# Separate constant semaphores, reordered norms and modulation blocks, and squares on ScalarE in a transformer layer

### Which function is being tuned?

```python
mod = (silu(c) @ wmod).reshape(4, 6, 1, 2048)
sa, ca, ga, sb, cb, gb = mod[:, 0], ..., mod[:, 5]      # ga, gb clamped away from 0
h = layernorm(x) * (1 + ca) + sa
q, k, v = h @ Wq.T + bq, h @ Wk.T + bk, h @ Wv.T + bv   # 16 / 8 / 8 heads of 128
q, k = rope(q), rope(k)
qp, kp = feat(q), feat(k)      # y = z / max(|z|, 1e-6); [sin(y @ R.T), cos(y @ R.T)] / sqrt(128)
kv  = einsum('bhsf,bhsd->bsfd', kp, v)                  # sum over heads, per position
out = einsum('bhsf,bsfd->bhsd', qp, kv)
x = x + ga * (out @ Wo.T + bo)
h = layernorm(x) * (1 + cb) + sb
x = x + gb * (top2_experts(h) + shared_expert(h))
```

### What was edited?

The input vector of the modulation and the identity matrix get semaphores of their own, and the other seven constants are loaded behind the input tiles and waited for by VectorE after the norms. GpSimd issues its first weight load once two input tiles have landed. Five norms, not two, are transposed ahead of the first modulation column, and the rest ahead of the second. The squares move from VectorE to ScalarE. The feature of a step precedes the reciprocal of the norms on VectorE. The 16 rows are computed at steps 1, 4, ..., 46, the gates' rows first, and the seventh projection block has its own place in `r3b`. The first projection waits for the affine results in quarters.

```diff
-MODS = [4, 5, 6, 7, 0, 1, 2, 3] + list(range(8, 24))
-MOD_STEP = {}
-for _i in range(8):
-    MOD_STEP[8 * (_i // 2) + (2, 5)[_i % 2]] = 8 + _i
-for _i in range(6):
-    MOD_STEP[32 + 8 * (_i // 3) + (1, 4, 6)[_i % 3]] = 16 + _i
-MOD_STEP[50] = 22
-MOD_STEP[53] = 23
+MODS = [4, 5, 6, 7, 0, 1, 2, 3, 8, 9, 10, 11, 20, 21, 22, 23] + list(range(12, 20))
+MOD_STEP = {1 + 3 * _i: 8 + _i for _i in range(16)}
...
+        slot_q[6] = r3b[:, 8192:16384]
-        wo_blk = [slot_s[0], slot_s[1], R2[:, 0:8192], r4b[:, 4096:12288]]
+        wo_blk = [slot_s[1], slot_s[0], R2[:, 0:8192], r4b[:, 4096:12288]]
-                  (slot_s[0], ld_s[0], 12), (slot_s[1], ld_s[1], 14)]
+                  (slot_q[6], ld_q[6], 1), (slot_s[0], ld_s[0], 13)]
...
 sync_prog:
-            s.dma_start(scolf[:], dram["crowp"]).then_inc(const_sp, 16)
+            s.dma_start(scolf[:], dram["crowp"]).then_inc(scol_ld, 16)
             for t in range(8):
                 s.dma_start(rsf[:, t * 2048:(t + 1) * 2048],
                             dram["xin"][t * 128:(t + 1) * 128, :]).then_inc(x_ld[t], 16)
                 if t == 0:
-                    s.dma_start(identf[:], dram["ident"]).then_inc(const_sp, 16)
+                    s.dma_start(identf[:], dram["ident"]).then_inc(ident_ld, 16)
-                    (rt three times, num, bqc, bkc, ebias)
+            (rt three times, num, bqc, bkc, ebias)
...
 gpsimd_prog:
+            g.wait_ge(x_ld[1], 16)
             load_mod(g, 0)
             load_mod(g, 1)
...
-            for i in range(2, 7):
+            for i in range(2, 8):
                 load_mod(g, i)
             g.wait_ge(ln_tr, 8)
             load_blk(g, 0)
-            for i in (7, 8, 9):
-                load_mod(g, i)
+            load_mod(g, 8)
             g.wait_ge(ln_tr, 16)
             load_blk(g, 1)
-            for i in (10, 11):
+            for i in (9, 10, 11):
                 load_mod(g, i)
             g.wait_ge(u_mm, 8)
             load_blk(g, 2)
-            for i in (12, 13):
+            load_mod(g, 12)
+            g.wait_ge(aff_a, 8)
+            g.wait_ge(aff_v, 8)
+            load_blk(g, 6)
+            for i in (13, 14):
                 load_mod(g, i)
...
-            for i in (19, 20, 21):
+            for i in (20, 21, 22, 23):
                 load_mod(g, i)
-            g.wait_ge(mod_mm, 21)
-            load_blk(g, 6)
-            for i in (22, 23):
-                load_mod(g, i)
+            g.wait_ge(mod_mm, 23)
+            load_blk(g, 7)
             g.wait_ge(mod_mm, 24)
-            load_blk(g, 7)
-            g.wait_ge(u_mm, 56)
             load_wo(g, 0)
...
 pe_proj:
-                t.wait_ge(aff_a, 8)
-                t.wait_ge(aff_v, 8)
+                t.wait_ge(col_v, col_ops(7))
...
+                if p == 0 and ic % 4 == 0:
+                    t.wait_ge(aff_a, ic // 2 + 2)
+                    t.wait_ge(aff_v, ic // 2 + 2)
...
 pe_wo: the wait for the bias row moves from ahead of the first matmul to ahead of its bias matmul
 tensor_prog:
-            t.wait_ge(const_sp, 16 * 9)
+            t.wait_ge(ident_ld, 16)
             t.wait_ge(scol_done, 1)
-            for i in range(4):
-                pe_ln(t, 2 * i)
-                pe_ln(t, 2 * i + 1)
-                pe_mod_col(t, i)
-            for i in range(4, 8):
+            for i in range(5):
+                pe_ln(t, i)
+            pe_mod_col(t, 0)
+            for i in range(5, 8):
+                pe_ln(t, i)
+            for i in range(1, 8):
                 pe_mod_col(t, i)
...
 act_proj:
             s.activation(qb[n % 2], P[p % 2], AF.Identity, bias=col).then_inc(u_ev, 1)
+            s.wait_ge(u_ev, p + 1)
+            if n >= 2:
+                s.wait_ge(n2_mm, n - 1)
+            s.activation(sq[n % 2], qb[n % 2], AF.Square).then_inc(sq_a, 1)
...
 scalar_prog:
-            s.wait_ge(const_sp, 16 * 9)
+            s.wait_ge(scol_ld, 16)
...
 dve_unit:
-            v.tensor_mul(sq[n % 2], qb[n % 2], qb[n % 2]).then_inc(u_q, 1)
...
 vector_prog:
-            v.wait_ge(const_sp, 16 * 9)
+            dve_ln(v, 0)
+            for i in range(1, 8):
+                if i == 6:
+                    v.wait_ge(ident_ld, 16)
+                    dve_col(v, 0)
+                dve_ln(v, i)
+                dve_xt(v, i - 1)
+            dve_xt(v, 7)
+            v.wait_ge(const_sp, 16 * 7)
             (rc, rs, onesr, invhl and phase are set, as before)
...
+                if qk_unit(p - 6) is not None:
+                    dve_feat(v, qk_unit(p - 6))
                 n = qk_unit(p - 1)
                 if n is not None and n % 4 == 3:
                     dve_inverse(v, n // 4)
-                if qk_unit(p - 6) is not None:
-                    dve_feat(v, qk_unit(p - 6))
```

More of the change, by code:

```diff
@@ L299, in _build @@
         const_sp = sem("const_sp")
+        scol_ld = sem("scol_ld")
+        ident_ld = sem("ident_ld")
+        sq_a = sem("sq_a")
         const_pool = sem("const_pool")
@@ L303, in _build @@
         ld_s = [sem("ld_s0"), sem("ld_s1")]
-        ld_q = {2: sem("ld_q2"), 3: sem("ld_q3"), 5: sem("ld_q5")}
-        ld_wo = [ld_s[0], ld_s[1], sem("ld_wo2"), sem("ld_wo3")]
+        ld_q = {2: sem("ld_q2"), 3: sem("ld_q3"), 5: sem("ld_q5"), 6: sem("ld_q6")}
+        ld_wo = [ld_s[1], ld_s[0], sem("ld_wo2"), sem("ld_wo3")]
         bo_ld = sem("bo_ld")
@@ L422, in _build @@
         mrow = modr[0:1, :]
-        sgn = r3b[0:1, 8192:8704]
+        sgn = r3b[0:1, 0:512]
         rtf = [modr[:, 0:64], modr[:, 64:128]]
@@ L488, in _build @@
                   (slot_q[5], ld_q[5], 1), (slot_q[3], ld_q[3], 3),
-                  (slot_s[0], ld_s[0], 12), (slot_s[1], ld_s[1], 14)]
+                  (slot_q[6], ld_q[6], 1), (slot_s[0], ld_s[0], 13)]
         def mod_at(i):
-            if i < 22:
-                return i % 2, i // 2 + 1
-            return 1, i - 10
+            return i % 2, i // 2 + 1
         def feat_of(n):
@@ L511, in sync_prog @@
                 if t == 0:
-                    s.dma_start(identf[:], dram["ident"]).then_inc(const_sp, 16)
[L513 to L519, removed]
+                    s.dma_start(identf[:], dram["ident"]).then_inc(ident_ld, 16)
+            s.dma_start(rtf[0], dram["rt"]).then_inc(const_sp, 16)
+            s.dma_start(rtf[1][0:64], dram["rt"][64:128, :]).then_inc(const_sp, 16)
+            s.dma_start(rtf[1][64:128], dram["rt"][0:64, :]).then_inc(const_sp, 16)
+            s.dma_start(numb[:], dram["num"]).then_inc(const_sp, 16)
+            s.dma_start(bqc[:], dram["bqc"]).then_inc(const_sp, 16)
+            s.dma_start(bkc[:], dram["bkc"]).then_inc(const_sp, 16)
+            s.dma_start(ebc, dram["ebias"].broadcast_to([128, 8])).then_inc(const_sp, 16)
             for p in range(STEPS):
@@ L600, in load_mod @@
             half, _ = mod_at(i)
-            if i >= 22:
-                g.wait_ge(mod_mm, i)
-            elif i >= 2:
+            if i >= 2:
                 g.wait_ge(mod_mm, i - 1)
@@ L663, in gpsimd_prog @@
             load_blk(g, 3)
-            for i in (14, 15):
+            for i in (15, 16):
                 load_mod(g, i)
@@ L667, in gpsimd_prog @@
             load_blk(g, 4)
-            for i in (16, 17, 18):
+            for i in (17, 18, 19):
                 load_mod(g, i)
@@ L671, in gpsimd_prog @@
             load_blk(g, 5)
-            for i in (19, 20, 21):
+            for i in (20, 21, 22, 23):
                 load_mod(g, i)
-            g.wait_ge(mod_mm, 21)
-            load_blk(g, 6)
-            for i in (22, 23):
-                load_mod(g, i)
+            g.wait_ge(mod_mm, 23)
+            load_blk(g, 7)
             g.wait_ge(mod_mm, 24)
-            load_blk(g, 7)
-            g.wait_ge(u_mm, 56)
             load_wo(g, 0)
-            g.wait_ge(u_q, 3 * 48)
+            g.wait_ge(u_q, 2 * 48)
             g.dma_start(bo_row, dram["bo"]).then_inc(bo_ld, 16)
@@ L884, in pe_norm2 @@
             u, b = n % 4, n // 4
-            t.wait_ge(u_q, 3 * n + 3)
+            t.wait_ge(sq_a, n + 1)
             if u == 0 and b:
@@ L900, in pe_feat @@
                 t.wait_ge(f_v, 3 * n - 2)
+            t.wait_ge(u_q, 2 * n + 2)
             t.matmul(P[3], rc, qc[n % 7], start=True, stop=False)
@@ L906, in pe_wo @@
             if w < 16 and tile == 0:
-                t.wait_ge(ld_wo[ob], 16 * (13, 15, 1, 1)[ob])
+                t.wait_ge(ld_wo[ob], 16 * (13, 14, 1, 1)[ob])
             if w == 0:
-                t.wait_ge(bo_ld, 16)
                 t.wait_ge(o_ev, 16)
@@ L925, in pe_wo @@
                     pe_pending(t, STEPS + w, j // 5)
+            if w == 0:
+                t.wait_ge(bo_ld, 16)
             t.matmul(bank, onesr[0:1], bo_row[:, ob * 512:(ob + 1) * 512],
@@ L1178, in act_proj @@
             if n >= 2:
-                s.wait_ge(u_q, 3 * n - 3)
+                s.wait_ge(u_q, 2 * n - 2)
             col = bkc[:, n // 2:n // 2 + 1] if n < 16 else bqc[:, n // 2 - 8:n // 2 - 7]
```

(8 more changed lines are left out.)

### Where does the old version spend its time?

One profiled execution on the slowest core, in us unless ns is written; L12 is line 12 of the kernel. 1 busy time (PEld: TensorE's weight loads), 2 busy tenths in 40 slices (PEclk: granted clock), 3 DMA queues, 4 the chain that ended last, 5 costly groups with the idle time before them and its releaser, 6 DMA issues.

```text
span 2028.6 us, 26487 instructions; the slowest of 8 cores (1984.4 to 2028.6 us)
## 1 busy us (share of the span) xinstructions
PE 1384.8 (68%) x7818; PEld 744.0 (37%) x7818; DVE 604.8 (30%) x1134; ACT 381.5 (19%) x632; POOL 287.1 (14%) x370
## 2 busy tenths in 40 slices
PE   0645888998756885739979587878877827624480
PEld 0422322333222332314435465656666603211230
DVE  1622665530444543441035011011011002130333
ACT  0411333320133222211024121111121100000000
POOL 1000000000000224431030111101111000121123
PEclk9867989999877987869999688989888959766785
DMA  9799876479933534259876677778977799999997
GB/s 198 156 145 170 147 135 118 91 123 179 135 63 99 109 108 142 83 137 172 168 211 235 125 117 132 134 136 151 159 129 133 128 167 228 165 272 172 281 263 228
DMA packets 82477, 316.74 MB, mean 156 GB/s; under 512 B 18464, under 2 KB 18720, under 8 KB 68016
## 3 DMA queue, kind: packets, MB, share of 16 engines
q0 software_dynamic: 41008, 218.26, 60.8%
q1 hardware_dynamic: 32128, 80.00, 12.7%
q10 hardware_dynamic: 9216, 16.78, 3.0%
HBM read 448.81 MB, written 55.61 MB: 249 GB/s over the span
## 4 chain that ended last, share of the span: by engine, by line
PE 38%; DMA 34%; DVE 10%; issue 7%; another core or an unknown queue 4%; ACT 4%; POOL 2%; DVEq 0%; SPq 0%; ACTq 0%; POOLq 0%
DMA ring<-wup 10%; PE pb L1081 9%; PE pb L874 6%; PE pb L958 5%; DMA AW<-wmod 5%; DMA w2r<-wdn 4%; PE pb L922 4%; DMA yd<-RS 3%; PE pb L816 3%; PE pb L1111 2%; PE pb L1056 2%; DMA few<-ebias 2%; DVE invhl L1413 2%; DMA out<-AW 2%
## 5 line engine op out<-in xcount | busy, mean ns | idle before, releaser
L1081 PE MATMUL pb<-ring,RS 128*128 x2048 | 292.0, 287 | 68.5 <-DVE rowsA L1651 41.8
L1081 PEld LDWEIGHTS pb<-ring,RS 128*128 128x128 bf16 x2048 | 205.2, 101 | 129.3 <-issue 83.0
L1111 PE MATMUL pb<-w2r,R 128*128 x512 | 127.3, 412 | 138.0 <-DMA w2r<-wdn 103.7
L1081 PE MATMUL pb<-ring,AW 128*128 x896 | 135.6, 290 | 25.4 <-DVE rowsA L1651 14.3
L1111 PEld LDWEIGHTS pb<-w2r,R 128*128 128x128 bf16 x512 | 53.2, 104 | 211.8 <-issue 160.3
L874 PE MATMUL pb<-R,RS 128*128 128x512 bf16 x512 | 124.3, 399 | 4.3 <-ACT R L1157 4.3
L714 POOL DMA_DIRECT2D ring<-wup x128 | 67.9, 539 | 384.0 <-PE pb L1081 382.6
L1663 DVE TENSOR_TENSOR RS<-pb,AW 128x512 f32<-128x512 f32 x92 | 61.4, 687 | 194.7 <-DMA AW<-dmod 90.9
L958 PE MATMUL pb<-RS,AW 128*128 128x512 bf16 x512 | 112.3, 382 | 9.8 <-DMA AW<-sw1i 6.5
L1081 PEld LDWEIGHTS pb<-ring,AW 128*128 128x128 bf16 x896 | 92.2, 103 | 49.0 <-issue 33.7
L739 POOL DMA_INDIRECT AW<-yd,posI x64 | 63.0, 985 | 229.9 <-DMA out<-AW 118.1
(11 more groups left out here) (206 smaller groups left out, 1738.4 us busy)
## 6 DMA issues: line engine op xcount, KB each, us to landing
ring<-wup POOLq DMA_DIRECT2D x128, 512.0 KB, 21.3
AW<-wmod POOLq DMA_DIRECT2D x24, 2048.0 KB, 18.6
w2r<-wdn POOLq DMA_DIRECT2D x32, 1024.0 KB, 39.0
yd<-RS SPq DMA_DIRECT2D x92, 256.0 KB, 12.5
RS<-xin SPq DMA_DIRECT2D x8, 1024.0 KB, 30.1
R<-x1d SPq DMA_DIRECT2D x8, 1024.0 KB, 7.8
x1e<-R SPq DMA_DIRECT2D x8, 1024.0 KB, 5.6
AW<-x1e ACTq DMA_DIRECT2D x32, 256.0 KB, 11.3
```

The costliest lines, as they stand in the source:

```text
L1081: ins = t.matmul(P[i // 2][:, (i % 2) * 256:(i % 2) * 256 + 256], hg[b][:, k * 128:(k + 1) * 128], ring[k][:, bass.ds(off[b], 256)], start ...
L1111: ins = t.matmul(P[n % 8], hb[b][:, k * 128:(k + 1) * 128], w2r[(8 * p + k) % NDN][:, bass.ds(off[b], 512)], start=(k == 0), stop=(k == 7))
```

### How fast was the old version?

| Reading | Value |
|---|---|
| Time, median of 3 (range) | 2041.51 us (2036.38 to 2066.61) |
| The profiled execution: time, span of its slowest core | 2030.17 us, 2028.6 us |
| Busy in the span: TensorE, VectorE, ScalarE, GpSimd | 68%, 30%, 19%, 14% |
| Chain that ended last: TensorE, DMA, VectorE, issue | 38%, 34%, 10%, 7% |
| Chain, by line: projections L874, reciprocal of the norms L1413 | 6%, 2% |
| Granted TensorE clock, mean of that core | 0.846 |

### What happened to the run time?

The edit saved 3.8% of the run time.

The changed kernel takes 0.962 of the time of the kernel before, with a 95% interval of 0.9551 to 0.9689. Two of its four runs were disturbed (the granted clock of one die, or of both, was lower), so its median of 2012.76 us says little; the undisturbed runs took 1960.55 and 1956.66 us, against a middle of 2036.4 us for those of the kernel before.

What follows compares the result with a forecast made beforehand. Until the projection steps end, transfers were taken to limit the kernel as often as TensorE. Gains of 25, 60, 8 and 6 us, together about 99 off 2041.5, gave 1943 us, 8 in 10 between 1912 and 1982.

Steps and rivals of the forecast that it cites:

- The start, 25 us: Before the first projection: constants off the first norm, two input tiles before weights; start near 155 not 180 us, 25 us gained.
- Transfer waits in the projections, 60 us: Projections, 434 to 567 us: spreading rows and loading the seventh block early hides 60 of 71 us of transfer waits.
- Reciprocal and squares, 8 us: VectorE in the projections: reciprocal (about 40 us of chain) moves behind features, squares leave; TensorE and transfers take over, 8 us gained.
- the way to a slower kernel: Transfers stay the limit, reciprocal delays next units some 4 us per group, start given back: about 2060 us; over 2% slower 0.02.
- The bias wait, 6 us: Before the output projection: the wait of 6 us for the bias goes.
- Everything later only shifts: After the output projection begins: everything later only shifts, with no gain or loss of its own counted.

### Why was the prediction right in direction and too large?

**Main cause.** The output projection began at 574.8 us, not 648.1 (means of eight cores). These 73 us come from three parts of about equal size: the earlier start (first projection at 155.2 us, not 177.8, so 22.6 us), the schedule of rows and loads (29.2 us lost when it alone was put back), and the shorter VectorE pipeline (28.0 us lost when squares and reciprocal were both put back). The last two were each shown by a run with that part altered; of the start, a run shows half (11.4 us lost when the first weight load was no longer held). The largest single edit is the order on VectorE: the kernel before with nothing changed but the feature ahead of the reciprocal took 0.9864 of its time (0.9811 to 0.9917), and began its output projection 27.3 us earlier. The parts overlap: with the 7.9 us of the bias wait, which used to lie ahead of the output projection, they add up to 88.

**The total: right, but too large, and near in part by luck.** The forecast was 99 us less than before; the ratio of 0.962 is about 77 us (3.8% of 2036), and the slowest cores of the two profiled executions differ by 69.6 us (2028.6 and 1959.0). Two terms missed by far in opposite directions, the transfers about 30 us too large and the reciprocal 20 us too small, and so the sum came out nearer than its terms.

**The start, 25 us: right in size, wrong in its reason.** The step said that the constants come off the first norm, and that two input tiles go ahead of the weights. It gained 22.6 us. With all nine constants waited for again, but the weights still held, the first projection slipped by 0.8 us only. With the weights not held, it slipped by 11.4 us. The constants had been late because the first weight loads ran beside them: the last of them took 34.8 us to land in the kernel before, and 4.8 us with all nine waited for and the weights held. The other 11 us belong to the new order of the norms, to the first projection's wait in quarters, and to constants that no longer stand in the way when weights run beside them; these were not separated.

**Transfer waits in the projections, 60 us: the step that failed.** It took the transfer pieces of the chain (25, 29 and 18 us) for time that could be won. (The chain has a fourth such piece there, 18.05 us from 525.00 us, which the step left out.) In the kernel before, TensorE was busy for 102.25 of the 132.67 us from 434.33 to 567 us: in its own list of waits it has 23.8 us on weight loads there, and 6.6 us on VectorE, which stood behind the 29 us store of a row. Putting the old schedule back cost 29.2 us, not 60. About half of that was no weight load at all: VectorE, which works in order, stood up to 37.9 us behind the store of a row, and with two buffers for a row's result, 14.1 of the 29.2 us came back. Neither the seventh block's place of its own (0.6 us when taken away) nor two late rows alone (5 us) makes up the cost; it takes the old rows and the old loads in one stretch. What the remaining 15 us are made of was not isolated; the waits left there are mostly weight loads (33.1 us, against 10.2 with the change).

The Trainium skill, "DMA: Bandwidth & Descriptors", section "Queues, rings and completion order", says that SyncE's transfers share one ring on each DMA engine and that each engine takes its descriptors in order. With the old schedule put back, the trace agrees as far as it shows: SyncE spent 25.9 us on issuing eight value loads, the store that VectorE needed was issued at their end, and this store of 2 KB took 26.3 us from there to land. An earlier store, with no value load ahead of it, took 28.7 us, so the value loads are not the only transfers that hold such a store; which others do was not tested.

**Reciprocal and squares, 8 us: the mis-sized term.** It measured 28 us, of which the squares are 8.4 and the order 19.6 (27.3 when the order alone was changed in the kernel before). The step said that TensorE and the transfers would take over as soon as VectorE was relieved. But the list of waits had 27.5 us in which TensorE waited for the feature, because each feature that followed a reciprocal stood 3.34 us behind it. The stop also cost clock: 16 matmuls took 6.35 us after it at a granted clock of 0.56, against 3.63 us at 1.00 elsewhere, and the granted clock of steps 0 to 31 rose from 0.92 to 0.97 on the same core once the order was turned. TensorE's busy time for the same steps fell by 6.9 us with it (189.47 to 182.56), about a third of the gain there. The forecast even named this order as the way to a slower kernel, as the reciprocal would delay the next units by 4 us per group. A wait for the reciprocal does remain (13.9 us in all in steps 0 to 31), but it replaced a longer one (23.8 us for the feature).

The Trainium skill, "VectorE: DVE Perf Modes", section "First, the fixed hardware budget", says that the reciprocal is an iterative divide with a repeat count of 8. The trace agrees in kind but does not show the count: on the same 4x512 tile the reciprocal took 3.34 us, and simple operations 0.41 and 0.68 us, so it was 4.9 to 8.1 times as long.

**The bias wait, 6 us: nearly right.** TensorE waited 7.9 us ahead of its first matmul; now it computes first and waits 4.0 us ahead of the bias matmul, so 3.9 us are gone (both on the slowest core).

**"Everything later only shifts": wrong by 8 us.** The first stage of the experts took 471.4 us from its first to its last matmul before, and 479.0 after (means of eight cores). So of the 73 us gained up to the output projection, 63.1 are left in the mean span of the eight cores (2009.9 and 1946.8 us); the 4 us of the bias wait that moved behind that point are in the difference too. TensorE's waits for the expert weights in that stage, on the slowest core, before and then after:

```profile
PE pb L1081 <- DMA ring<-wup: 13.8, 17, 1.4
```

```profile
PE pb L1080 <- DMA ring<-wup: 21.5, 25, 1.8
```

### What carries over to other kernels?

A transfer in the chain says what released a step, not that the engine was idle; size a gain by the waiting engine's own list of waits (here 30.4 us of waits in the stretch against 29.2 us that the schedule was worth, where the chain suggested 71). On an engine that works in order, put what the bottleneck waits for next ahead of slow work that is needed later: moving one reciprocal of 3.34 us behind the feature was worth more than any other single edit tried here. A small store can hold a whole engine when large transfers are under way (2 KB took 26 to 29 us to land here), so give its source a second buffer, which was worth 14.1 us, or compute the row earlier.

### What was not expected of the hardware?

The closer together the cores reach the experts, each counted from its own first instruction, the longer that stage is. Over the ten kernels profiled here, those whose cores begin it within 12 to 24 us of each other took 478.4 to 483.2 us for it (means of eight cores), and those spread over 29 to 42 us took 471.0 to 472.3 us. All cores run the same number of matmuls on expert weights (2,944), and on the slowest cores the waits for these weights grew from 13.8 to 21.5 us. That the cores crowd each other at the memory is only a reading of this: no run tested it, and the traces do not show how far apart the cores' first instructions are.
